# Reordering the first quarter of a routed attention block: Wq^T Wk first, then y of 256 tokens twice, then the hidden products

### Which function is being tuned?

```python
xn = layernorm(x)
q, k, v = xn @ Wq, xn @ Wk, xn @ Wv
s = softmax(q @ k.T / sqrt(512)) @ v
r = relu(xn @ W1 + b1) @ W2 + b2                  # 256 hidden, 16 experts
r = r * sigmoid(tanh(xn @ Wg1 + bg1) @ Wg2 + bg2)
e = argmax(softmax(r))
g = silu(xn * expert_scales[e] + expert_biases[e])
out = x + s * g
```

### What was edited?

The loads bring the third pair of weight slices ahead of x's first tiles. The products of A run without transposes until the last slice, where two tiles of x are turned; the last eight products go bank by bank so that A's first slice is complete early. Then come y of tokens 0 to 255, y of 256 to 511 (units of 12 products with 256 columns), the eight h units, y of 512 to 1023, and the rest as before. The other six tiles of x are turned beside units 1, 7 and 8, and W1's high parts are made beside units 0, 2, 3 and 4. Wv is split in four slices, after the last h's remainder.

```diff
-    units = []
-    for n in range(NH):
-        units += [("h", n, c) for c in range(HC)] + [("y", n, c) for c in range(KC)]
+    Y_COLS = (slice(0, BANK // 2), slice(BANK // 2, BANK), slice(BANK, T))
+    units = [("y", n, c) for n in range(2) for c in range(KC)]
+    units += [("h", n, c) for n in range(NH) for c in range(HC)]
+    units += [("y", 2, c) for c in range(KC)]
     units += [("s", 0, c) for c in range(NT)] + [("v", t, 0) for t in range(NT)] + [("s", 1, c) for c in range(NT)]
...
+    x_beside = {1: 2, 7: 4, 8: 6}
+    w1_beside = {0: 0, 2: 1, 3: 2, 4: 3}
...
-    XT_BANKS = (4, 5, 6, 7, 4, 2, 4, 2)
+    XT_BANKS = (4, 7, 2, 3, 4, 2, 4, 2)
...
@@ loads @@
             load_qk(0)
             load_qk(1)
+            load_qk(2)
             load_x(0, slice(0, 2))
-            load_qk(2)
+            load_qk(3)
             load_x(1, slice(2, 4))
-            load_qk(3)
...
@@ GpSimd @@
+            wk_lo_part(0)
+            wk_lo_part(1)
+            wk_lo_part(2)
+            invert_std(0)
+            wk_lo_part(3)
+            invert_std(1)
+            w1_lo_part(0)
+            w1_lo_part(1)
             invert_std(2)
+            w1_lo_part(2)
             invert_std(3)
+            w1_lo_part(3)
             pool.wait_ge(wv_loaded, 16)
-            pool.tensor_copy(wvT[0][:], wv_raw[:]).then_inc(wv_hi, 1)
-            pool.wait_ge(wv_hi, 1)
-            pool.tensor_tensor(wvT[1][:], wv_raw[:], wvT[0][:].bitcast(F32), ALU.subtract).then_inc(wv_lo, 1)
+            pool.wait_ge(h_lo, NH * HC)
+            for k in range(KC):
+                pool.tensor_copy(wvT[0][:, k], wv_raw[:, k]).then_inc(wv_hi, 1)
+                pool.wait_ge(wv_hi, k + 1)
+                pool.tensor_tensor(wvT[1][:, k], wv_raw[:, k], wvT[0][:, k].bitcast(F32), ALU.subtract).then_inc(wv_lo, 1)
...
@@ VectorE @@
             wq_lo_part(0)
             wq_lo_part(1)
+            wq_lo_part(2)
             dve.wait_ge(x_loaded[0], 16)
             moments(0, 2)
-            wq_lo_part(2)
+            wq_lo_part(3)
             apply_norm(0)
             dve.wait_ge(x_loaded[1], 16)
             moments(2, 4)
-            wq_lo_part(3)
-            apply_norm(1)
-            for t in range(TH):
-                xt_lo_part(t)
+            xt_lo_part(0)
+            xt_lo_part(1)
             for v in range(KC):
                 dve.wait_ge(a_hi, v + 1)
                 split_lo(A[1][:, v, :], ps[:, v, :], A[0][:, v, :], a_lo)
+            apply_norm(1)
...
@@ TensorE @@
                 for k in range(KC):
+                    if a_parts:
+                        pe.wait_ge(a_lo, k + 1)
...
             for k in range(KC):
                 if k:
                     pe.wait_ge(qk_hi, 2 * k + 2)
-                a_products(k, 0, 0)
-                if k >= KC - 2:
-                    turn_x(2 * (k - KC + 2))
-                    turn_x(2 * (k - KC + 2) + 1)
-                pe.wait_ge(q_lo, k + 1)
-                a_products(k, 1, 0)
-                pe.wait_ge(k_lo, k + 1)
-                a_products(k, 0, 1, last=(k == KC - 1))
+                a_products(k, 0, 0, range(KC))
+                if k == KC - 1:
+                    turn_x(0)
+                    turn_x(1)
+                    pe.wait_ge(q_lo, KC)
+                    pe.wait_ge(k_lo, KC)
+                    for v in range(KC):
+                        a_products(k, 1, 0, (v,))
+                        a_products(k, 0, 1, (v,), last=True)
+                else:
+                    pe.wait_ge(q_lo, k + 1)
+                    a_products(k, 1, 0, range(KC))
+                    pe.wait_ge(k_lo, k + 1)
+                    a_products(k, 0, 1, range(KC))
...
-                if u == 0:
-                    pe.wait_ge(xt_lo, TH)
+                if kind == "y" and n < 2 and c == 0:
+                    pe.wait_ge(xt_lo, 2 * (n + 1))
```

More of the change, by code:

```diff
@@ L61, in routed_attention_block @@
         ranks[u] = len(ranks) + 1
-    last_h = [HC - 1, HC + KC + HC - 1]
+    last_h = [2 * KC + HC - 1, 2 * KC + 2 * HC - 1]
     first_s = [u for u, (kind, n, c) in enumerate(units) if kind == "s" and c == 0]
@@ L129, in routed_attention_block @@
             wv_raw = sb("wv_raw", [P, KC, D], F32, dies)
+            w1g_raw = sb("w1g_raw", [P, HC, KC, P], F32, dies)
         st_keys = sb("st_keys", [P, NT, BANK], F32)
@@ L133, in routed_attention_block @@
             wk_raw = sb("wk_raw", [P, KC, D], F32, dies)
-            w1g_raw = sb("w1g_raw", [P, HC, KC, P], F32, dies)
         with ExitStack() as dies:
@@ L305, in invert_std, with w1_lo_part @@
                 pool.tensor_tensor(rstd[:, 1, a:b], rstd[:, 0, a:b], epsc[:, 1, :], ALU.pow).then_inc(rstd_done, 1)
[L307 to L313, removed]
+            def w1_lo_part(c):
                 pool.wait_ge(w1_hi, c + 1)
@@ L381, in unit @@
                 elif kind == "y":
-                    split_hi(yT[0][:, c, n * BANK:(n + 1) * BANK], src, yv_hi)
+                    cols = Y_COLS[n]
+                    split_hi(yT[0][:, c, cols], src[:, 0:cols.stop - cols.start], yv_hi)
                 elif kind == "s":
                     if n == 0 and c == 0:
-                        act.wait_ge(wv_lo, 1)
+                        act.wait_ge(wv_lo, KC)
                     if n:
@@ L418, in _ @@
             xt_hi_part(1)
[L419 to L424, removed]
             for v in range(KC):
@@ L428, in _, with w1_hi_part @@
             act.wait_ge(bias_loaded, 16)
+            def w1_hi_part(c):
+                act.wait_ge(w1g_loaded[c], 16)
+                split_hi(w1g[0][:, c], w1g_raw[:, c], w1_hi)
             for u in range(U):
@@ L433, in _ @@
                 unit(u)
[L434 to L439, removed]
+                if u in x_beside:
+                    xt_hi_part(x_beside[u])
+                    xt_hi_part(x_beside[u] + 1)
+                if u in w1_beside:
+                    w1_hi_part(w1_beside[u])
                 if u == last_h[1] + 3:
@@ L494, in unit @@
                 if kind == "y":
-                    half = slice(n * BANK, (n + 1) * BANK)
-                    split_lo(yT[1][:, c, half], src, yT[0][:, c, half], yv_lo)
+                    cols = Y_COLS[n]
+                    split_lo(yT[1][:, c, cols], src[:, 0:cols.stop - cols.start], yT[0][:, c, cols], yv_lo)
                 else:
@@ L637, in _, with split_w2 @@
                 split_lo(A[1][:, v, :], ps[:, v, :], A[0][:, v, :], a_lo)
[L638 to L642, removed]
+            apply_norm(1)
+            def split_w2():
+                dve.wait_ge(w2_loaded, (1 + HC // 2) * 16)
+                dve.wait_ge(w2_split, 1)
+                dve.tensor_copy(w2s[:, :, 0:LO], w2raw[:]).then_inc(w2_split, 1)
+                dve.wait_ge(w2_split, 2)
+                split_lo(w2s[:, :, LO:2 * LO], w2raw[:], w2s[:, :, 0:LO], w2_split)
             for u in range(U):
@@ L651, in _ @@
                         shift(0, c + 2)
-                if u == 0:
+                if u in x_beside:
+                    xt_lo_part(x_beside[u])
+                    xt_lo_part(x_beside[u] + 1)
+                if u == 3:
                     dve.wait_ge(x_loaded[2], 16)
                     moments(4, 6)
-                if u == 1:
+                if u == 4:
                     moments(6, 8)
+                if u == 5:
                     apply_norm(2)
-                if u == 2:
+                if u == 6:
                     apply_norm(3)
[L660 to L665, removed]
+                    split_w2()
                 for half in range(NH):
@@ L708, in _, with products @@
             SPLIT3 = ((0, 0), (0, 1), (1, 0))
-            def products(dst, stat, mov):
+            def products(dst, stat, mov, a_parts=False):
                 for k in range(KC):
+                    if a_parts:
+                        pe.wait_ge(a_lo, k + 1)
                     for s, (a, m) in enumerate(SPLIT3):
@@ L727, in turn_x, with a_products @@
                 mm.then_inc(xt_full, 1)
-            def a_products(k, part, mov, last=False):
-                for v in range(KC):
+            def a_products(k, part, mov, which, last=False):
+                for v in which:
                     if k == part == mov == 0:
@@ L833, in _ @@
                     pe.wait_ge(a_lo, UNIT_BANKS[u] + 1)
-                if u == 0:
-                    pe.wait_ge(xt_lo, TH)
+                if kind == "y" and n < 2 and c == 0:
+                    pe.wait_ge(xt_lo, 2 * (n + 1))
                 if u == last_h[0] + 1:
-                    pe.wait_ge(a_lo, KC)
-                if u == last_h[0] + KC + 1:
                     pe.wait_ge(xt_lo, NT)
                 if u in first_s:
-                    pe.wait_ge(yv_lo, KC * (first_s.index(u) + 1))
+                    pe.wait_ge(yv_lo, KC * (first_s.index(u) + 2))
                 if u == first_v:
-                    pe.wait_ge(wv_lo, 1)
+                    pe.wait_ge(wv_lo, KC)
                 if kind == "h" and n == 0:
@@ L849, in _ @@
```

(8 more changed lines are left out.)

### What does the profiler show before the change?

One profiled execution on the slowest core, in us unless ns is written; L12 is line 12 of the kernel. 1 busy time (PEld: TensorE's weight loads), 2 busy tenths in 40 slices (PEclk: granted clock), 3 DMA queues, 4 the chain that ended last, 5 costly groups with the idle time before them and its releaser, 6 DMA issues.

```text
span 202.3 us, 2174 instructions; the slowest of 8 cores (198.4 to 202.3 us)
## 1 busy us (share of the span) xinstructions
PE 191.5 (95%) x836; PEld 157.1 (78%) x836; DVE 122.0 (60%) x202; ACT 68.2 (34%) x116; POOL 52.2 (26%) x48
## 2 busy tenths in 40 slices
PE   5698899959999999999999999999999999999993
PEld 5476688837888888878888888888888888888893
DVE  1578768993321244536765688988453799932242
ACT  3336545422134222123422577633311395000000
POOL 1556803940000000073420254420000098300000
PEclk9789699996999999999888999988899998889999
DMA  5899700000000000039981000490000101021111
GB/s 111 278 305 314 245 2 0 0 0 0 3 0 0 2 0 0 3 54 285 203 245 42 3 0 0 57 357 0 3 0 0 53 0 53 3 104 52 52 52 52
DMA packets 7434, 14.84 MB, mean 73 GB/s; under 512 B 1408, under 2 KB 1920, under 8 KB 7296
## 3 DMA queue, kind: packets, MB, share of 16 engines
q1 hardware_dynamic: 6272, 10.52, 16.8%
q0 software_dynamic: 1152, 4.19, 8.5%
HBM read 12.61 MB, written 2.10 MB: 73 GB/s over the span
## 4 chain that ended last, share of the span: by engine, by line
PE 83%; DVE 8%; DMA 4%; POOL 1%; SPq 1%; ACT 1%; issue 0%
PE ps L714 54%; PE ps L824 23%; DVE xn L473 6%; DMA xn<-x 4%; PE ps L739 2%; PE ps L778 2%; DVE st L464 1%; PE ps L726 1%; POOL rstd L305 1%; DVE h_lo L456 1%; POOL rstd L303 1%; PE ps L806 1%; PE ps L799 0%; PE ps L792 0%; PE ps L786 0%
## 5 line engine op out<-in xcount | busy, mean ns | idle before, releaser
L824 PE MATMUL ps<-V_hi,PT_hi 128*128 128x512 f32 (+1 forms) x72 | 27.5, 382 | 0.0
L824 PE MATMUL ps<-V_hi,PT_lo 128*128 128x512 f32 (+1 forms) x72 | 27.2, 378 | 0.0
L824 PE MATMUL ps<-V_lo,PT_hi 128*128 128x512 f32 (+1 forms) x72 | 27.2, 377 | 0.0
L714 PE MATMUL ps<-yT_hi,xnT_hi 128*128 128x512 f32 x64 | 26.3, 411 | 0.0
L714 PE MATMUL ps<-yT_hi,xnT_lo 128*128 128x512 f32 x64 | 26.3, 411 | 0.0
L714 PE MATMUL ps<-yT_lo,xnT_hi 128*128 128x512 f32 x64 | 26.3, 410 | 0.0
L328 POOL DMA_INDIRECT rows<-expert_table,expert x8 | 8.8, 1099 | 52.7 <-DVE expert L545 43.8
L341 POOL TENSOR_TENSOR total<-total,st_keys 128x512 f32<-128x512 f32 x12 | 18.0, 1502 | 8.9 <-ACT st_keys L404 8.2
L389 ACT ACTIVATE st_keys<-ps 128x512 f32<-128x512 f32 x16 | 9.6, 598 | 31.4 <-PE ps L714 31.4
L456 DVE TENSOR_TENSOR PT_lo<-st_keys,PT_hi 128x512 fp32r<-128x512 f32 x16 | 18.8, 1190 | 0.0
L824 PEld LDWEIGHTS ps<-V_hi,PT_lo 128*128 128x128 f32 x72 | 14.2, 197 | 2.4
(11 more groups left out here) (109 smaller groups left out, 372.7 us busy)
## 6 DMA issues: line engine op xcount, KB each, us to landing
xres<-x SPq DMA_DIRECT2D x1, 2048.0 KB, 9.9
out<-xres SPq DMA_DIRECT2D x7, 256.0 KB, 2.0
wk_raw<-Wk SPq DMA_DIRECT2D x4, 256.0 KB, 6.6
xn<-x SPq DMA_DIRECT2D x2, 512.0 KB, 8.3
w1g_raw<-W1g SPq DMA_DIRECT2D x4, 256.0 KB, 9.8
xn<-x SPq DMA_DIRECT2D x1, 1024.0 KB, 11.8
wv_raw<-WvT SPq DMA_DIRECT2D x1, 1024.0 KB, 10.4
wq_raw<-Wq SPq DMA_DIRECT2D x3, 256.0 KB, 7.4
```

The lines of the kernel that those rows point to most:

```text
L714: mm = pe.matmul(dst, stat(a, k), mov(m, k), start=(k == 0 and s == 0), stop=(k == KC - 1 and s == 2))
L824: mm = pe.matmul(dst, PT[n][a][:, c, first:first + P], V[m][:, c, cols], start=(c == 0 and s == 0), stop=(c == NT - 1 and s == 2))
```

### How fast was the old version?

| what | value |
|---|---|
| time, median of 3 runs (lowest to highest) | 209.55 us (202.45 to 307.15) |
| the profiled execution | 204.07 us |
| its span, slowest core | 202.3 us |
| spans of the eight cores | 198.4 to 202.3 us |
| mean granted TensorE clock, per core | 0.933 to 0.958 |
| TensorE busy | 191.5 us (95%) |
| VectorE, ScalarE, GpSimd busy | 122.0, 68.2, 52.2 us |

### Faster or slower?

Run time went down by 2.0%.

The changed kernel takes 198.81 us (median of 10 runs) against 203.54 us (median of 10) for the kernel before; the ratio is 0.9796, with a 95% interval of 0.9764 to 0.9827. The kernel is faster, but whether by more than 2% stays open, since the interval reaches to both sides of 0.98. The profiled execution took 199.52 us, with spans of 194.2 to 197.7 us (before: 204.07 us, 198.4 to 202.3 us).

The account below looks back on a forecast made before the run. TensorE was taken as the bound. First scores at 76.6 us against 80.0 gave 3.4 us, plus up to one from a milder clock: a gain of 4 from 204.07 and 202.45, so 199.3 us, range 196.0 to 203.5.

Parts of the forecast that it names:

- The stall beside Wv's splits: GpSimd's 4.63 us Wv subtraction slows a VectorE pair; h waits: 2.2 us idle, about 1.7 us lost to clock; 3.9 us goes.
- The front: Before y, x's transposes between Wq^T Wk products wait, gaps 0.90 and 0.75 us, clock 0.72; up to one us from milder clock.
- The products of Wq^T Wk: At the front, on TensorE: they should end near 18.5 us instead of 25.25; y then needs A split.
- The first y unit: After the Wq^T Wk products: end put at 21.9 us, VectorE's four pieces of A's split taking 2.48 us behind x's.
- 52.2 us of work: First y unit to first score unit: columns of 208 products of 512, less that unit's, at 0.232 us, and 32 transposes.
- 2.5 us for clock and waits: Low clock for some microseconds after the new gap before y, and next transposes waiting on x: 2.5 us together.
- The way to the other side: y waits on one VectorE queue, near half clock to 30 us, Wv delays y and routing: 205 us; no separate chance given.
- the 5 us of gaps: In the slower case, gaps from y waiting unit by unit for A and x from one VectorE queue add 5 us.
- TensorE never stands still from 50 us on: In the trace's windows TensorE is always busy from 50 us on; only what empties or slows it earlier can be won.

### Why was the prediction right, and where its steps were off?

The main cause of the gain is that Wv's splits on GpSimd no longer hold VectorE. With these splits alone cut in four slices and moved behind the hidden products, the old order otherwise kept, the kernel took 193.0 us against 197.08 us, a ratio of 0.9802 (0.9761 to 0.9844); the whole change on the same chip had 0.9788 (0.9749 to 0.9827). In the first measurement the change took the kernel from 203.54 to 198.81 us, a ratio of 0.9796 (0.9764 to 0.9827), where 199.3 us was forecast, with the range of 196.0 to 203.5.

- *The stall beside Wv's splits costs 3.9 us and goes.* Right in its mechanism, and shown. In the kernel before, two normalisations beside a whole cast and subtraction of Wv took 6.84 us; in the changed kernel the same pair took 1.95 us beside a shorter instruction, and beside nothing it takes 1.00 us. The 2.2 us in which TensorE stood idle for the hidden layer's remainder are gone, and so are the 6.4 us behind them at a mean clock of 0.73 (0.50, which is 1.2 GHz, from 46 to 48 us). The size, 2.2 us and 1.7 us, was read on one core. All eight cores waited, but three of them kept a clock of 1.00 behind the wait. From the first unit to the first scores the old order took 53.1 to 55.0 us with the stall, 54.2 us in the mean, and 50.5 us without it: 2.7 to 4.4 us, 3.7 us in the mean.
- *The front brings about nothing of its own.* The forecast had it lose 0.5 us and perhaps get up to 1 us back from the clock. Nothing else was seen: on one chip the whole change and the splits alone differ by 0.1 us in their medians, 0.2 us in the mean start of the first scores, and a few tenths either way are within the noise. Its terms were off, though. The products of Wq^T Wk were to end near 18.5 us; the last one started at 20.48 us. The step that failed was leaving the arrival of the operands out of that term: TensorE waited 0.71 us for the last weight slice and then 1.25 us for the normalised x, whose first statistics began at 13.02 us instead of 10.42 us because its load now stood behind the third weight pair. The late x alone is not the cause: with the loads in their old order the wait for x went and one of 1.6 us for a weight slice came, with no gain. The first y unit ended at about 23.5 us, not 21.9.
- *Behind that unit, 52.2 us of work and 2.5 us for clock and waits.* Too much: first scores started at 74.98 us, 51.5 us behind it. The columns were counted rightly (202 products at 0.232 us are 46.9 us), which leaves 5.3 us for 32 transposes and the finer units; the transposes took 4.0 us, and matmuls of 256 columns start 0.117 us apart at full clock, half of the 0.232 us for 512. The transposes behind the first units did not wait on this core. The clock was 0.81 up to 30 us; there the small matmuls start 0.133 us apart, about 0.7 us over the 45 of them that ran so, where 2.5 us was put. The two errors, 1.6 us too little ahead and 3.2 us too much behind, partly cancelled, and that the total came within 0.5 us of the forecast is in part luck.
- *The way to the other side: y waits unit by unit, the clock stays low to 30 us, and late splits of Wv delay y and routing.* The first two came, but small. The first y unit did go at the pace of A's remainders, one slice per 0.5 to 0.6 us, and the clock did stay at 0.81 to 0.83 until 30 us on four of the eight cores, though not near the half that was feared; but TensorE's only listed wait there was 0.4 us, the 5 us of gaps did not come, and nothing waited for Wv.
- *TensorE never stands still from 50 us on, so only what lies before can be won.* This held for the gain: from the first scores to the end the slowest core took 122.3 us before and 122.7 us after. But TensorE did stand still at the very end (2.85 of the last 12 us), and its clock was not full there, 0.89 to 0.98 in windows of 20 us behind 80 us, 0.86 to 1.00 in the changed kernel.
- *What the forecast did not see.* The new order needs the late or sliced splits. With Wv's two whole instructions put back in the changed kernel, a VectorE copy of 0.22 us, which the change had moved beside them, lasted 4.52 us, TensorE waited 6.0 us, and the cores of an undisturbed die spanned 197.8 to 199.2 us where the kernel before averaged 194.0 to 194.9 us. And slices would do without a move: cut in four at their old place, the splits gave 0.9815 (0.9762 to 0.9868).

The Trainium skill, page "SBUF — State Buffer", section "Who interferes with whom", says that VectorE and GpSimd share one pair of ports under an exclusive lock: where VectorE runs in a mode that uses both of its port pairs, whoever starts first has the shared pair for the whole instruction, and copies, casts and tensor_scalar instructions of VectorE can enter such modes. The trace agrees: with whole splits put back, the 4.52 us copy ended at 42.01 us and GpSimd's 4.56 us subtraction, begun before it, at 41.93 us. By the same section a VectorE instruction with at most one input in SBUF does not contend, outside such modes; here a pair of subtractions from PSUM took 1.28 us beside GpSimd's slices and 1.28 us with GpSimd idle.

### What carries over to other kernels?

When a VectorE instruction is many times longer than its twins, look at what GpSimd ran in the same microseconds, and compare the lengths: an instruction that ends where GpSimd's ends was probably held, not slow. Cutting the long GpSimd instruction in pieces gave as much here, within the intervals, as moving it, without touching the order of the work. Before crediting a bundled change to its largest part, run its smallest part alone. And read a stall on every core before pricing it: the wait here was the same on all eight, the low clock behind it was not.

### What did the runs show of the hardware that was not expected?

- The length of a hold does not follow the size of the held work: a normalisation that takes about 0.5 us lasted 4.80 us, and a copy of 0.22 us lasted 4.52 us, each beside a GpSimd subtraction of 4.6 us.
- GpSimd can be the one that waits. Beside the h remainder, which reads two operands from SBUF and took its usual 0.69 us, a slice's subtraction took 1.63 us, where an undisturbed one takes 1.28 us.
- The same wait of 2.2 to 2.3 us left the clock at 1.00 on three cores and brought it to 0.76 to 0.88 (43 to 50 us) on the other five, in one execution; what decides between them stays open.
- The granted clock differs between measurements, and the ratio hardly does: the changed kernel took 198.81 us at mean clocks of 0.94 to 0.95 in the first measurement, and 193.14 us at 1.00 in a later one, while the ratio to the kernel before was 0.9796 and 0.9788.
